# Second attention associated the other way: tokens times folded output weight first, transposed probabilities times that

**Trace summary.** The page is one execution under the profiler, slowest core; times in us unless marked ns, Lnnn a source line. Parts: engine busy times, 40 slices in busy tenths (PEclk is TensorE's granted clock), DMA queues, the critical chain, the costliest instruction groups (busy, mean ns, idle before and its releaser), DMA issues.

```text
span 101.6 us, 1894 instructions; the slowest of 8 cores (99.9 to 101.6 us)
## 1 busy us (share of the span) xinstructions
PE 93.8 (92%) x675; PEld 80.5 (79%) x675; DVE 58.5 (58%) x191; ACT 49.5 (49%) x116; POOL 26.3 (26%) x53
## 2 busy tenths in 40 slices
PE   5999996698689989999999999999999999999990
PEld 5596884596446559877899999899999999898880
DVE  0203379436871035565938443595579797788921
ACT  3121110335676425561329464944698787751740
POOL 7649189599995000000000000005000000000000
PEclk9999999959999999999999999999999999999999
DMA  2999999950000000000000000000000000000001
GB/s 51 189 307 278 308 314 323 325 197 0 0 0 0 0 0 6 6 0 0 0 0 0 6 0 0 0 0 0 6 0 0 0 0 0 3 6 0 0 0 52
DMA packets 2058, 6.04 MB, mean 59 GB/s; under 512 B 241, under 2 KB 1025, under 8 KB 1794
## 3 DMA queue, kind: packets, MB, share of 16 engines
q1 hardware_dynamic: 1904, 5.77, 18.8%
q10 hardware_dynamic: 146, 0.17, 0.7%
HBM read 5.81 MB, written 0.13 MB: 58 GB/s over the span
## 4 chain that ended last, share of the span: by engine, by line
PE 81%; DVE 12%; issue 2%; ACT 2%; POOL 0%; DVEq 0%; POOLq 0%
PE PS L377 10%; PE PS L670 7%; PE PS L752 4%; PE PS L743 4%; PE PS L443 4%; PE PS L764 3%; PE PS L503 3%; DVE mx L1084 3%; PE PS L434 2%; PE PS L654 2%; PE PS L755 2%; PE PS L729 2%; PE PS L733 2%; PE PS L655 2%; PE PS L659 2%; PE PS L730 2%
## 5 line engine op out<-in xcount | busy, mean ns | idle before, releaser
L377 PE MATMUL PS<-zeros 128*128 128x128 f32 x120 | 18.4, 296 | 1.1 <-POOL zeros L312 1.1
L377 PEld LDWEIGHTS PS<-zeros 128*128 128x128 f32 x120 | 16.6, 209 | 2.0 <-POOL zeros L312 1.1
L367 POOL TENSOR_TENSOR xs_hi<-xs,zeros 128x256 fp32r<-128x256 f32 x1 | 0.7, 729 | 37.6 <-DVE xs L1145 37.6
L670 PE MATMUL PS<-w,hT 128*128 128x128 f32 x64 | 8.4, 277 | 0.0
L670 PEld LDWEIGHTS PS<-w,hT 128*128 128x128 f32 x64 | 7.7, 191 | 0.5 <-issue 0.5
L955 ACT ACTIVATE hT<-PS,in_b 128x256 f32<-128x256 f32 x16 | 6.6, 471 | 3.0 <-PE PS L670 2.9
L1232 DVE SCALAR_TENSOR_TENSOR tok<-PS,comb,tok 128x128 f32<-128x128 f32 x16 | 4.9, 346 | 5.3 <-PE PS L670 5.3
L981 ACT ACTIVATE p<-PS,mn 128x256 f32<-128x256 f32 x16 | 6.7, 474 | 1.1 <-DVE mn L1253 0.6
L343 POOL TENSOR_TENSOR wfold<-wraw 128x1143 f32<-128x1143 f32 x3 | 6.3, 2090 | 0.0
L359 POOL TENSOR_TENSOR w_hi<-w,zeros 128x256 fp32r<-128x256 f32 x8 | 5.8, 728 | 1.1 <-DMA w<-dram_w 1.1
L360 POOL TENSOR_TENSOR w_lo<-w,w_hi 128x256 fp32r<-128x256 f32 x8 | 5.8, 727 | 0.6
(11 more groups left out here) (263 smaller groups left out, 223.7 us busy)
## 6 DMA issues: line engine op xcount, KB each, us to landing
w<-dram_w SPq DMA_DIRECT2D x2, 1024.0 KB, 14.2
wraw<-dram_wv SPq DMA_DIRECT2D x1, 576.0 KB, 6.5
woT<-dram_wo SPq DMA_DIRECT2D x1, 576.0 KB, 8.5
wraw<-dram_wq SPq DMA_DIRECT2D x1, 576.0 KB, 9.9
wraw<-dram_wk SPq DMA_DIRECT2D x1, 576.0 KB, 11.1
wf1raw<-dram_wf SPq DMA_DIRECT2D x1, 256.0 KB, 14.7
wf<-dram_wf SPq DMA_DIRECT2D x1, 256.0 KB, 14.8
in_a<-dram_a SPq DMA_DIRECT2D x1, 208.0 KB, 2.8
```

The costliest lines, as they stand in the source:

```text
L377: pe.matmul(PS[:, bank, 0:P], zeros[:, 0:P], zeros[:, 0:P], start=True, stop=True)
L670: i = pe.matmul(PS[:, bank, at:at + C], hT[:, e % 2, hc, P * c:P * c + P], w2[:, e, hc, :], start=(hc == 0), stop=(hc == HC - 1))
```

**Timings so far.**

| | before |
|---|---|
| time, median of 3 runs | 104.19 us (104.0 to 104.34) |
| time of the profiled execution | 103.72 us |
| its span, slowest of 8 cores | 101.6 us (cores 99.9 to 101.6 us) |
| granted TensorE clock of the cores | 0.982 or 0.983 in three cores, 0.999 to 1.0 in five |
| busy: TensorE, VectorE, ScalarE, GpSimd | 92%, 58%, 49%, 26% of the span |
| chain that ended last | TensorE 81%, VectorE 12%, ScalarE 2%, issue 2% |
| VectorE copy of 128x256 float32 from PSUM (L1176) | 0.42 us |
| ScalarE copy of 128x128 float32 from PSUM (L939) | 0.27 us |
| VectorE copy of 128x128 float32 from PSUM (L1178) | 0.29 us |

**Task.**

```python
def _L2_attn_ref(x, Wq, bq, Wk, bk, Wv, bv):
    q = jnp.einsum('bnd,ed->bne', x, Wq) + bq
    k = jnp.einsum('bnd,ed->bne', x, Wk) + bk
    v = jnp.einsum('bnd,ed->bne', x, Wv) + bv
    att = jax.nn.softmax(jnp.einsum('bne,bme->bnm', q, k), axis=-1)
    return jnp.einsum('bnm,bme->bne', att, v)
...
t = t + _L2_attn_ref(_ln_t(t), L2_attn_Wq, L2_attn_bq, L2_attn_Wk, L2_attn_bk, L2_attn_Wv, L2_attn_bv)
t = t + _L2_ffn_ref(_ln_t(t), L2_ffn_Wr, L2_ffn_br, L2_ffn_W1, L2_ffn_b1, L2_ffn_W2, L2_ffn_b2)
```

**Modification.** The attention's output is probabilities times tokens times the folded output weight. Before, the first product is taken first. After, the second is: TensorE multiplies the tokens (`x2`, transposed) by `mo[:, L2HEAD, :]` to `xm2`, 129 columns for each chunk, in the place of two filler matmuls while ScalarE copies the folded queries. VectorE copies `xm2` out of PSUM between its rest of the folded third-attention scores (L1165) and the first row minimum. After the transposed probabilities are copied, four matmuls of 129 columns accumulate the output directly. The context matmuls, their two copies (one on ScalarE, one on VectorE), the two output matmuls and their semaphores are gone.

```diff
--- before.py
+++ after.py
@@ -142,7 +142,7 @@
         a8, x2, q2 = sb("a8", [P, C]), sb("x2", [P, T]), sb("q2", [P, T])
         mn2 = sb("mn2", [P, NCH])
         p2, pt2 = sb("p2", [P, NCH, T]), sb("pt2", [P, NCH, T])
-        ctx2 = sb("ctx2", [P, T])
+        xm2 = sb("xm2", [P, NCH, C + 1])
         rr2 = sb("rr2", [P, NCH])
 
 
@@ -204,10 +204,9 @@
         a8_ready, a8_done, a_ready, ahi_done, alo_done = sems("a8_ready a8_done a_ready ahi_done alo_done")
         x2_done, q2_ready, q2_done, s2_ready, min2_done, exp2_done, pt2_ready = sems(
             "x2_done q2_ready q2_done s2_ready min2_done exp2_done pt2_ready")
-        ctx2_ready, out2_ready, out2_added = sems("ctx2_ready out2_ready out2_added")
+        xm2_ready, xm2_done, out2_ready, out2_added = sems("xm2_ready xm2_done out2_ready out2_added")
 
         pt2_copied = [sem(f"pt2_copied{c}") for c in range(NCH)]
-        ctx2_copied = [sem(f"ctx2_copied{c}") for c in range(NCH)]
 
         route_ready, rl_done, rexp_done, comb_done, combt_ready, combt_done, b2_ready = sems(
             "route_ready rl_done rexp_done comb_done combt_ready combt_done b2_ready")
@@ -276,7 +275,7 @@
         V_BANK, MAX_BANK, ROW_BANK, S1_BANK = 4, ((2, 3), (6, 7)), 4, ((0, 1), (2, 3))
         U1_BANK, UT_BANK, AT_BANK, TOK_BANK = (5, 0), (4, 1), (4, 5), (6, 7)
         A8_BANK, A_BANK = 0, (2, 3)
-        XT_BANK, Q2_BANK, S2_BANK, PT2_BANK, CTX2_BANK, OUT2_BANK = (0, 5), 1, (4, 5), (6, 7), (0, 1), (4, 5)
+        XT_BANK, XM2_BANK, Q2_BANK, S2_BANK, PT2_BANK, OUT2_BANK = (0, 5), 0, 1, (4, 5), (6, 7), (4, 5)
         ROUTE_BANK, H_BANK, EO_BANK, WF_BANK = 7, (3, 4, 2, 1), (5, 6, 0), 1
         S3_BANK, PT3_BANK, CTX3_BANK, Q3_BANK, OUT3_BANK = (0, 1), (2, 3), (4, 5), 6, 7
         XSUM_BANK, F1_BANK, F_BANK, RES_BANK = (0, 7), (1, 2, 3, 4), 5, 6
@@ -609,7 +608,11 @@
                 pe.wait_ge(x2_done, c + 1)
                 i = pe.matmul(PS[:, Q2_BANK, P * c:P * c + P], a8[:, :], x2[:, P * c:P * c + P], start=True, stop=True)
             i.then_inc(q2_ready, 1)
-            keep_clock(2, S2_BANK[0])
+            pe.wait_ge(mo_ready, 1)
+            for c in range(NCH):
+                i = pe.matmul(PS[:, XM2_BANK, (C + 1) * c:(C + 1) * c + C + 1], x2[:, P * c:P * c + P], mo[:, L2HEAD, :],
+                              start=True, stop=True)
+            i.then_inc(xm2_ready, 1)
             pe.wait_ge(q2_done, 1)
             for c in range(NCH):
                 pe.matmul(PS[:, S2_BANK[c], 0:T], q2[:, P * c:P * c + P], x2[:, :], start=True, stop=True).then_inc(s2_ready, 1)
@@ -621,15 +624,12 @@
                 for k in range(NCH):
                     i = pe.transpose(PS[:, PT2_BANK[c], P * k:P * k + P], p2[:, c, P * k:P * k + P], ident)
                 i.then_inc(pt2_ready, 1)
+            pe.wait_ge(xm2_done, 1)
             for c in range(NCH):
                 pe.wait_ge(pt2_copied[c], 1)
                 for k in range(NCH):
-                    i = pe.matmul(PS[:, CTX2_BANK[c], 0:P], xs[:, 0, k, :], pt2[:, k, P * c:P * c + P], start=(k == 0), stop=(k == NCH - 1))
-                i.then_inc(ctx2_ready, 1)
-            pe.wait_ge(mo_ready, 1)
-            for c in range(NCH):
-                pe.wait_ge(ctx2_copied[c], 1)
-                pe.matmul(PS[:, OUT2_BANK[c], 0:C + 1], ctx2[:, P * c:P * c + P], mo[:, L2HEAD, :], start=True, stop=True).then_inc(out2_ready, 1)
+                    i = pe.matmul(PS[:, OUT2_BANK[c], 0:C + 1], pt2[:, k, P * c:P * c + P], xm2[:, k, :], start=(k == 0), stop=(k == NCH - 1))
+                i.then_inc(out2_ready, 1)
 
             pe.wait_ge(loaded["s"], 16)
             pe.wait_ge(loaded["wf1"], 16)
@@ -935,8 +935,6 @@
 
             act.wait_ge(pt2_ready, 1)
             act.copy(pt2[:, :, 0:P], PS[:, PT2_BANK[0], 0:T].rearrange("p (k t) -> p k t", k=NCH)).then_inc(pt2_copied[0], 1)
-            act.wait_ge(ctx2_ready, 1)
-            act.copy(ctx2[:, 0:P], PS[:, CTX2_BANK[0], 0:P]).then_inc(ctx2_copied[0], 1)
 
 
             act.wait_ge(var_done[1], NCH)
@@ -1167,6 +1165,8 @@
                                          ALU.mult, ALU.subtract).then_inc(alo_done, 1)
 
             rest_scores(0)
+            dve.wait_ge(xm2_ready, 1)
+            dve.tensor_copy(xm2[:, :, :], PS[:, XM2_BANK, 0:NCH * (C + 1)].rearrange("p (c f) -> p c f", c=NCH)).then_inc(xm2_done, 1)
 
             for c in range(NCH):
                 dve.wait_ge(s2_ready, c + 1)
@@ -1174,8 +1174,6 @@
             rest_scores(1)
             dve.wait_ge(pt2_ready, 2)
             dve.tensor_copy(pt2[:, :, P:T], PS[:, PT2_BANK[1], 0:T].rearrange("p (k t) -> p k t", k=NCH)).then_inc(pt2_copied[1], 1)
-            dve.wait_ge(ctx2_ready, 2)
-            dve.tensor_copy(ctx2[:, P:T], PS[:, CTX2_BANK[1], 0:P]).then_inc(ctx2_copied[1], 1)
             for c in range(NCH):
                 o2 = PS[:, OUT2_BANK[c], 0:C + 1]
                 dve.wait_ge(out2_ready, c + 1)
```

**Estimate beforehand.** The prediction took latency, a short chain between TensorE, ScalarE and VectorE in the second attention, to bound the stage, not throughput. Its sum was 104.19 - 0.81 = 103.4 us, range 103.0 to 104.0, with chance 0.87 of faster.

**Effect.** Faster: a run takes 0.7% less time than it did.

The changed kernel took 103.12 us (median of 18 runs) against 104.03 us for the kernel before, timed beside it (median of 18). The ratio is 0.993, with a 95% interval of 0.990 to 0.996: faster by 0.7%. The forecast was 103.4 us, within 103.0 to 104.0.

A forecast was written before the change was run, and what follows sets the result against it.

The forecast's parts named there:

- first reciprocal: VectorE, second attention: would start at 46.66 us, when the first half of the context instructions released its old copy.
- its sum: Whole kernel: 104.19 us before, less 0.81 us saved up to VectorE's second reciprocal, gives 103.4 us.
- second reciprocal: VectorE, after the first token update (46.87 to 47.22 us): would start at about 47.22 in place of 48.03, 0.81 us saved.
- its base: The time of the kernel before that the forecast subtracted from: 104.19 us.
- TensorE lose 0.87 us: TensorE's order loses the four output instructions, 0.87 us, so the filler ahead of the transposes doesn't hold them back.
- VectorE's chain: VectorE's reciprocals and token update in the second attention: 0.81 us saved, the smaller of the two sides, setting the gain.
- a copy of 0.43 us: Added 258-column VectorE copy before the first minimum: ends near 43.9 us, 0.1 to spare; starting late might cost 0.1 to 0.2.
- a price of zero: TensorE: four added matmul instructions replace four fillers and cost nothing; the added VectorE copy fits in its free time.
- a second dip of the clock: Slowest core: thinner TensorE work brings a second low granted clock, adding 1.7 us, 105.1 us; chance of slower 0.05.

**Why the prediction was right.**

**The cause.** The change is faster, 103.12 against 104.03 us with a ratio of 0.993 (0.990 to 0.996). The outputs of the attention now come straight from the transposed probabilities, while the extra product, tokens times folded output weight, is made and copied at a time when TensorE did filler work and VectorE waited. From the copy of the probabilities to the first reciprocal the traces have 2.08 us before and 1.23 us after. The whole stage between the two sets of token transposes shrank from 9.16 to 8.32 us on all cores. With the same product and the same copy moved behind the transposes of the probabilities, the stage took 9.19 us and the kernel 0.9985 of the time before (0.996 to 1.001): put there, the other association gains nothing.

**Which of the removed work paid.** The prediction began its sum at the release of the two old context copies and ended it at the reciprocals, without dividing the gain between the copies and the output matmuls. The runs divide it. With the copies alone taken out the stage went from 9.16 to 8.96 us, 0.20 us. With the output matmuls gone as well, and nothing added (so the folded weight is left out of the output), it was 8.28 us, 0.68 us more. The copies were worth little because chunk 0's copy ran beside chunk 1's context matmuls, and the output matmul of chunk 0 stands behind those in TensorE's order with or without a copy. In that last kernel chunk 0's reciprocal stands behind four matmul instructions, with the copies alone gone behind ten. The output matmuls taken out without the copies weren't tried, nor was the old association with chunk 0's output ahead of chunk 1's context, so how much of the 0.68 us is the order and how much the number of matmuls is open.

**The size, step by step.** The prediction had the first reciprocal start 1.18 us after the start of the probabilities' copy. It came after 1.23 us, since the first weight load of the output matmuls starts 0.48 us after the start of that copy, where the one of the context matmuls started after 0.43. It had the second reciprocal wait for the end of the first token update, 0.56 us after the first reciprocal, and this step was a little wrong: it starts 0.48 us after it, at 46.73 us, while the update is recorded from 46.46 to 46.81. The kernel before already had the same overlap: its second reciprocal starts at 48.03 us, 0.47 after the first, while its update is recorded from 47.77 to 48.12. The two misses have opposite signs and partly cancel, which is luck, and 0.81 us forecast stands against 0.84 us measured (2.55 us from the copy to the second reciprocal before, 1.71 after). The times can't tell these apart, as the interval of the ratio stands for 0.4 to 1.0 us. Of the 0.28 us by which the time came below the forecast, 0.16 is its base: the kernel before took 104.03 us beside the changed one, and the sum began at 104.19. The Trainium skill (VectorE: DVE Perf Modes, section "The DRAIN you can't avoid") tells of a pipeline flush between two operations, and adds that one that isn't held starts earlier; the trace agrees with the second part, by 0.08 us.

**VectorE's side and TensorE's are about equal.** The prediction had TensorE lose 0.87 us and VectorE's chain 0.81. The traces have 0.86 (from 3.36 to 2.50 us between the copy of the probabilities and the fillers) and 0.84, and TensorE waits 0.16 us for the normalised tokens, as before (0.15). With the two copies alone taken out it waited 0.38 us for them: there VectorE's side held the gain to 0.20 us. With four filler instructions, 0.45 us, put back behind the outputs, the reciprocals didn't move and the stage took 8.58 us, 0.26 us more: there TensorE's side held it. So both sides had to get shorter.

**What is added costs nearly nothing.** Forecast were a copy of 0.43 us that ends 0.1 us before the first minimum, and a price of zero. The copy took 0.42 us, and VectorE then still waited 0.21 us for the scores. It started while the operation before it was recorded as running, at 42.93 us with that one's end at 43.01, and not behind it. With the product and the copy left out the stage was 0.04 us shorter. So that is their price, and it shows at the start of the output matmuls. Whether it is the one more wait in TensorE's program was not tried alone. The Trainium skill (Perfetto Trace Analysis, section "Per-instruction lifecycle") says that waits for semaphores and their propagation lie outside the recorded window of an instruction; the 0.12 us of "issue" in the chain at that place, 0.03 without the added part, would fit this and doesn't prove it.

**It reached the end.** From the end of the stage to the end of the span the cores took 50.5 to 50.7 us before and 50.6 to 50.9 after. The core that reached the attention at the same time in both, at full clock, had spans of 100.0 and 99.2 us. The way to the other side that the prediction named, a second dip of the clock, didn't come: the page has one dip, at the eighth and ninth slice of 40, ahead of the change.

**What to carry to other kernels.**

In a product (A·B)·C in which A comes late and B and C are known early, B·C can be made while A is computed, and A·(B·C) then ends the chain. It pays only if that product, with its copy out of PSUM, fits where both engines wait, so find the idle stretch in the trace first and see what its end waits for. A removed copy can be worth less than its length where something else runs beside it (here two copies of 0.27 and 0.29 us were worth 0.20); ask what stands behind it in the order of the engine that takes it.

**What the runs showed of the hardware.**

The same stage took the same time within 0.02 us on all eight cores of a kernel, whatever the clock had been before, but in the profiled execution of before they came to it up to 1.8 us apart (40.03 to 41.79 us), and this is where most of the spread of its spans arises. The three cores that came last, at 41.70 to 41.79 us, are those with a dip of the granted clock at 18 to 24 us, in part while the weights still arrive. The dip isn't the whole of it: in the changed kernel a core at full clock (1.000) came to the stage at 41.32 us and the one with the dip at 41.33. Before the change, core 3 and core 2 (the row's columns are the stretch, its length, busy time and instructions of PE, PEld, DVE, ACT and POOL, the granted clock, the DMA share and GB/s):

```profile
18.00:21.00 3.00, 2.40 (x10) 2.00 (x11) 1.15 (x3) 0.91 (x2) 1.79 (x4) 0.81 0.95 316
21.00:24.00 3.00, 3.00 (x21) 2.64 (x19) 0.94 (x2) 1.95 (x3) 2.84 (x5) 0.63 0.26 96
```

```profile
18.00:21.00 3.00, 2.46 (x15) 2.07 (x16) 1.08 (x3) 0.92 (x3) 2.32 (x4) 1.00 0.94 305
21.00:24.00 3.00, 2.67 (x23) 2.10 (x21) 2.48 (x4) 2.21 (x4) 2.84 (x5) 1.00 0.21 77
```

These two cores start the token copy at 41.79 and 40.24 us, 1.55 us apart. That is nearly twice the gain of the change, which is why an interval inside one stage told more here than the time of the kernel. What starts the dip, and what else sets the cores apart, is open.
